# A two-round graph network with a row normalisation: first blocks reordered, target rows multiplied by a count

### What is the reference?

```python
def gnn(h, src, dst):                      # x: 100000 x 128, 25000 edges sorted by dst
    has_msg = (segment_sum(ones, dst) > 0)[:, None]
    for t in range(2):
        m = concat([h[src], h[dst]], -1) @ W_msg[t].T + b_msg[t]
        agg = segment_sum(m, dst)
        gi = agg @ W_ih[t].T + b_ih[t]
        gh = h @ W_hh[t].T + b_hh[t]
        r = sigmoid(ir + hr); z = sigmoid(iz + hz)
        n = tanh(inn + r * hn)
        h = where(has_msg, (1 - z) * n + z * h, h)
    return h
out = layernorm(x + gnn(x, src, dst), eps=1e-5)
```

### Which lines change?

`deg_d` and `deg_rep` hold 16-bit unsigned counts, and round 1 too multiplies its target rows by them instead of scanning. The count rows are loaded for all 98 steps. The gates of step 0 and of step 49 are issued ahead of the transposes of the next block. In round 2 `back(g - 1)` lies within the gates of g, and final rows, their statistics and roots are taken a block sooner. In the preparation the first statistics move behind the bias rows, and parts of the weights' and indices' work change places and PSUM banks.

```diff
-        deg_d = nc.dram_tensor("deg_d", [1, EP], F32, kind="Internal").ap()
+        deg_d = nc.dram_tensor("deg_d", [1, EP], U16, kind="Internal").ap()
-        deg_rep = [sb(f"deg_rep{k}", [P, SLOTS]) for k in range(2)]
+        deg_rep = [sb(f"deg_rep{k}", [P, SLOTS], U16) for k in range(2)]
@@ sync: same_load, deg_load
-                    if g - 2 < NB:
-                        sp.wait_ge(scanned, g - 1)
+            def deg_load(g):
+                b, k = g % NB, g % 2
+                if g >= 2:
+                    sp.wait_ge(scanned, g - 1)
+                sp.dma_start(deg_rep[k][:, :], deg_d[:, cols(b)].broadcast_to([P, SLOTS])).then_inc(deg_in[k], 16)
             def row_load(g):
                 same_load(g)
+                deg_load(g)
                 degl_load(g)
@@ sync: first stores and loads
+            list_store(deg_out, deg_d[0], u_deg)
             list_store(deg_out, rows_d[1], b_hi)
             list_store(deg_out, rows_d[2], b_lo)
-            sp.wait_ge(deg_out, 4 * 16)
-            degl_load(0)
-            degl_load(1)
+            sp.wait_ge(deg_out, 6 * 16)
+            for g in range(2):
+                deg_load(g)
+                degl_load(g)
             spill(0)
-            list_store(deg_out, deg_d[0], f_deg)
@@ tensor: preparation
+            pe.wait_ge(w_copied, 2)
+            mult_msg(0, 0, psZ)
             pe.wait_ge(idx_f, 1)
...
             last.then_inc(idx_t, 1)
+            mult_msg(0, 1, psN)
...
-            mult_msg(0, 0, psZ)
-            mult_msg(0, 1, psN)
@@ tensor: turn_dst, gates, main loop
-                    pe.wait_ge(scanned, b)
                 nc.tensor.matmul(psI[:, :], WD[t][:, n_], dhT[v][:, :], start=False, stop=True).then_inc(i_done, 1)
+                if t == 1 and b >= 1:
+                    back(g - 1)
                 nc.tensor.matmul(psZ[:, :], WH[t][:, P:2 * P], h, start=False, stop=False)
...
+            gates(0)
             for g in range(2 * NB):
                 if g + 1 < NB:
                     turn_src(g + 1)
                     turn_dst(g + 1)
-                elif NB < g + 1 < 2 * NB:
+                elif NB + 1 < g + 1 < 2 * NB:
                     turn_src(g + 1)
                 if g == NB:
                     pe.wait_ge(w_taken, 5)
-                gates(g)
+                if g >= 1:
+                    gates(g)
+                if g == NB:
+                    turn_src(g + 1)
...
-                if g >= 1 and g != NB:
+                if 1 <= g < NB:
                     back(g - 1)
@@ scalar, round 1
-                if b + 1 < NB:
+                if 1 <= b < LAST:
                     evac_h(b + 1)
...
-                if b >= 1:
+                if b == 0:
+                    evac_h(1)
+                else:
                     evac_rows(b - 1)
@@ scalar, round 2
-                if b >= 4:
-                    f_apply(b - 4)
+                if b >= 3:
+                    f_apply(b - 3)
@@ vector: preparation
-            piece_stats([(s, j) for s in range(EARLY) for j in range(SUB // 2)])
             dve.wait_ge(lists_in, LISTS * 16)
...
-            def scan_dst(b):
-                v = b % 2
-                dve.wait_ge(hT_ready, b + 1)
-                if b >= 1:
-                    dve.wait_ge(scanned, b)
-                nc.vector.tensor_tensor_scan(dhT[v][:, :], same[v][:, :], psD[:, :],
-                                             dhT[1 - v][:, SLOTS - 1:SLOTS] if b >= 1 else 0.0,
-                                             ALU.mult, ALU.add).then_inc(scanned, 1)
+            def times_deg(g):
+                t, b = divmod(g, NB)
+                v = g % 2
+                dve.wait_ge(deg_in[v], (g // 2 + 1) * 16)
+                if t == 0:
+                    dve.wait_ge(hT_ready, b + 1)
+                else:
+                    dve.wait_ge(updated, b + 1)
+                nc.vector.tensor_tensor(dhT[v][:, :], deg_rep[v][:, :], hT[v][:, :] if t == 0 else h1[:, cols(b)],
+                                        ALU.mult).then_inc(scanned, 1)
@@ vector, round 1
             scan_src(0)
-            scan_dst(0)
+            times_deg(0)
             bias_rows(0, 3).then_inc(w_ready, 1)
+            piece_stats([(s, j) for s in range(EARLY) for j in range(SUB // 2)])
             for b in range(NB):
                 if b >= 1:
                     update(b - 1)
-                if b + 1 < NB:
+                if 1 <= b < LAST:
                     scan_src(b + 1)
-                    scan_dst(b + 1)
+                    times_deg(b + 1)
...
                 h_minus_n(b)
+                if b == 0:
+                    scan_src(1)
+                    times_deg(1)
@@ vector, round 2
-                if b >= 2:
-                    final_row(b - 2)
-                    y_stats(b - 2)
...
-                if b >= 3 and b % 2 == 1:
-                    y_root(m, range(0, 6))
                 add_input(g)
-                if b >= 3 and b % 2 == 1:
-                    y_root(m, range(6, 12))
+                if b >= 1:
+                    final_row(b - 1)
+                    y_stats(b - 1)
...
                 h_minus_n(g)
+                if b == 0:
+                    scan_src(g + 1)
+                    times_deg(g + 1)
                 ln_stats(g, 7, None)
                 ln_roots(g)
+                if b >= 2 and b % 2 == 0:
+                    y_root((b - 2) // 2, range(ROOT_STEPS))
             update(2 * NB - 1)
-            for b in range(NB - 2, NB):
-                final_row(b)
-                y_stats(b)
-            y_root((NB - 3) // 2, range(ROOT_STEPS))
-            y_root((NB - 1) // 2, range(ROOT_STEPS), 1)
+            final_row(LAST)
+            y_stats(LAST)
+            y_root(LAST // 2, range(ROOT_STEPS), 1)
```

More of the change, by code:

```diff
@@ L27 @@
 I32 = mybir.dt.int32
+U16 = mybir.dt.uint16
 ALU = mybir.AluOpType
@@ L48, in build @@
     assert FULL - P > 16 and (FULL - P) % 16 and C1 // 32 * 32 <= (FULL - P) // 16 * 16
-    assert SUBS - QUADS * QUAD == 2
+    assert SUBS - QUADS * QUAD == 2 and LAST % 2 == 0
     ROOT_STEPS = 12
@@ L148, in build @@
         b_same, b_hi, b_lo = (over_h1(P, BF16) for _ in range(3))
+        u_deg = over_h1(P, U16)
         wmsg_sb = [over_h1(2 * 2 * P).rearrange("p (c f) -> p c f", c=2) for _ in range(2)]
@@ L268, in unit_tiles, with idx_bank @@
             return range(u * UNIT, min(NT, (u + 1) * UNIT))
+        def idx_bank(k):
+            return psI[:, 0:2 * P] if k == 2 else psV[:, k * 2 * P:(k + 1) * 2 * P]
         def rank(c):
@@ L319, in degl_load @@
                                  rows_d[r:r + 1, cols(b)].broadcast_to([3, SLOTS])).then_inc(degl_in[d], 16)
+            def deg_load(g):
[3 more added lines that the diff above has]
+                sp.dma_start(deg_rep[k][:, :], deg_d[:, cols(b)].broadcast_to([P, SLOTS])).then_inc(deg_in[k], 16)
             def row_load(g):
                 same_load(g)
+                deg_load(g)
                 degl_load(g)
-            def deg_load(b):
-                k = b % 2
-                if b >= 2:
-                    sp.wait_ge(scanned, NB + b - 1)
-                sp.dma_start(deg_rep[k][:, :], deg_d[:, cols(b)].broadcast_to([P, SLOTS])).then_inc(deg_in[k], 16)
             def src_load(u):
@@ L407, in _ @@
             rows_store(NB - 1)
-            sp.wait_ge(deg_out, 6 * 16)
-            deg_load(0)
-            deg_load(1)
             def xd_load(b):
@@ L425, in _ @@
                     row_load(NB + b + 2)
-                    deg_load(b + 2)
                     xd_load(b + 2)
@@ L530, in _ @@
                 for c in range(2):
-                    to = (psZ, psN, psI)[k]
-                    last = nc.tensor.transpose(to[:, c * P:(c + 1) * P], f[:, c * P:(c + 1) * P], ident)
+                    last = nc.tensor.transpose(idx_bank(k)[:, c * P:(c + 1) * P], f[:, c * P:(c + 1) * P], ident)
             last.then_inc(idx_t, 1)
+            mult_msg(0, 1, psN)
             pe.wait_ge(ends_ready, 1)
@@ L536, in _ @@
                 for c in range(2):
-                    last = nc.tensor.matmul(psV[0:1, (2 * k + c) * P:(2 * k + c + 1) * P],
+                    last = nc.tensor.matmul(psS[0:1, (2 * k + c) * P:(2 * k + c + 1) * P],
                                             f[:, c * P + P - 1:c * P + P], ident, start=True, stop=True)
             last.then_inc(ends_row, 1)
-            pe.wait_ge(idx_ready, 1)
             pe.wait_ge(bm_ready, 1)
-            pe.wait_ge(w_copied, 2)
-            mult_msg(0, 0, psZ)
-            mult_msg(0, 1, psN)
+            pe.wait_ge(w_copied, 3)
+            mult_bias(0, psR)
             pe.wait_ge(carry_row, 1)
@@ L549, in _ @@
             last.then_inc(carry_in, 1)
-            mult_bias(0, psI)
             def turn_src(g):
@@ L678, in _ @@
             turn_dst(0)
-            pe.wait_ge(w_taken, 2)
-            pe.wait_ge(w_copied, 3)
+            pe.wait_ge(w_taken, 3)
+            gates(0)
             for g in range(2 * NB):
@@ L841, in _ @@
```

(31 more changed lines are left out.)

### What did one profiled run look like?

How to read it: one execution, slowest core, us unless ns; L and a number is a source line. 1 busy time by engine, 2 the same in 40 slices (tenths; PEclk the granted TensorE clock), 3 DMA queues, 4 the chain that set the end, 5 groups by cost and what they waited for, 6 DMA issues and landing times.

```text
span 1127.7 us, 15476 instructions
## 1 busy us (share of the span) xinstructions
PE 1036.9 (92%) x3895; PEld 506.1 (45%) x3895; DVE 890.4 (79%) x2171; ACT 762.6 (68%) x1904; POOL 783.0 (69%) x791
## 2 busy tenths in 40 slices
PE   4899999999999999999949999999999999999990
PEld 2444445544454444444414445444544454444440
DVE  6799988888879889788945877777777777877871
ACT  1486787899978989799856755555555555554341
POOL 5777777777777777763027277777777777777765
PEclk9899999999999999999978999999999999999995
DMA  6799889999898999989766544454444444444310
GB/s 190 232 314 300 305 289 321 304 353 341 298 343 294 345 328 319 308 313 333 263 228 194 185 137 137 132 138 120 137 134 133 127 138 132 139 116 117 114 48 31
DMA packets 118173, 246.09 MB, mean 218 GB/s; under 512 B 24762, under 2 KB 49193, under 8 KB 118084
## 3 DMA queue, kind: packets, MB, share of 16 engines
q1 hardware_dynamic: 89764, 193.51, 50.6%
q0 software_dynamic: 25088, 49.87, 15.8%
q10 hardware_dynamic: 3232, 1.72, 0.6%
HBM read 143.64 MB, written 102.93 MB: 219 GB/s over the span
## 4 chain that ended last, share of the span: by engine, by line
PE 43%; DVE 20%; ACT 19%; issue 8%; POOL 4%; DMA 3%; SPq 1%; DVEq 0%; ACTq 0%; POOLq 0%
ACT lnbuf L767 10%; DVE st L875 5%; PE psN L599 5%; PE psR L582 4%; PE psI L600 4%; PE psR L584 4%; PE psI L601 4%; PE psR L586 4%; PE psZ L604 4%; PE psZ L603 4%; PE psZ L602 4%; PE psV L632 2%; DVE aT L969 2%; POOL srcbuf L444 2%; PE psS L558 2%
## 5 line engine op out<-in xcount | busy, mean ns | idle before, releaser
L767 ACT ACTIVATE lnbuf<-lnbuf,small 128x128 f32<-128x128 f32 (+1 forms) x784 | 321.7, 488 | 9.7 <-DVE small L1035 8.8
L444 POOL DMA_INDIRECT srcbuf<-h_rows,pos x196 | 192.9, 984 | 125.9 <-DMA h_rows<-rows 61.4
L476 POOL DMA_INDIRECT out_rows<-h,idx x196 | 201.3, 1027 | 80.0 <-issue 58.2
L444 POOL DMA_INDIRECT srcbuf<-in_x,idx x192 | 191.3, 997 | 68.6 <-issue 58.0
L444 POOL DMA_INDIRECT dstbuf<-in_x,idx x192 | 188.3, 981 | 58.5 <-issue 55.5
L753 ACT ACTIVATE rn<-rn,bias 128x512 f32<-128x512 f32 x98 | 70.8, 722 | 145.0 <-DVE rn L998 144.9
L875 DVE BATCH_NORM_STATS2 st<-lnbuf 128x6 f32<-128x256 f32 x392 | 147.4, 418 | 8.9 <-DMA lnbuf<-in_x 8.9
L741 ACT ACTIVATE rn<-psR,bias 128x512 f32<-128x512 f32 x98 | 66.7, 681 | 105.5 <-PE psR L590 104.7
L969 DVE TENSOR_TENSOR_SCAN aT<-same,aT,psS 128x512 f32<-128x512 bf16 x96 | 122.1, 1272 | 4.1 <-PE psS L558 4.1
L1012 DVE TENSOR_TENSOR dd<-zz,dd 128x512 f32<-128x512 f32 x98 | 67.9, 693 | 72.3 <-ACT zz L748 71.2
L601 PE MATMUL psI<-dhT,WD 128*128 128x512 f32 x196 | 102.4, 605 | 0.0
(11 more groups left out here) (192 smaller groups left out, 1851.3 us busy)
## 6 DMA issues: line engine op xcount, KB each, us to landing
lnbuf<-in_x SPq DMA_DIRECT2D x97, 512.0 KB, 7.0
out_rows<-lnbuf SPq DMA_DIRECT2D x97, 512.0 KB, 6.2
same<-rows_d SPq DMA_DIRECT2D x98, 128.0 KB
h_rows<-srcbuf SPq DMA_DIRECT2D x49, 256.0 KB, 4.5
xd_spill<-dstbuf SPq DMA_DIRECT2D x49, 256.0 KB, 4.9
h_rows<-rows SPq DMA_DIRECT2D x49, 256.0 KB
deg_rep<-deg_d SPq DMA_DIRECT2D x49, 256.0 KB, 3.4
dstbuf<-xd_spill SPq DMA_DIRECT2D x49, 256.0 KB, 2.8
```

The lines of the kernel that those rows point to most:

```text
L444: nc.gpsimd.indirect_dma_start(out=buf[:, tcol(t)], out_offset=None, in_=rows_of, in_offset=bass.IndirectOffsetOnAxis(ap=index(t), axis=0) ...
L476: nc.gpsimd.indirect_dma_start(out=out, out_offset=bass.IndirectOffsetOnAxis(ap=idx[:, 2, c:c + 1], axis=0), in_=h1[:, tcol(c)], in_offset ...
L767: last = nc.scalar.activation(lnbuf[s % LN_RING][0:n, r, :], lnbuf[s % LN_RING][0:n, r, :], ACT.Identity, bias=small[v][0:n, 4, c:c + 1], ...
```

### What were the times without the change?

| | |
|---|---|
| time, median of 3 runs | 1130.59 us (1128.98 to 1130.69) |
| profiled execution: its time, its span | 1129.45 us, 1127.7 us |
| TensorE (PE) busy | 1036.9 us, 92% |
| VectorE (DVE) busy | 890.4 us, 79% |
| ScalarE (ACT) busy | 762.6 us, 68% |
| GpSimd (POOL) busy | 783.0 us, 69% |
| TensorE busy from 0 to 20 and 20 to 40 us | 6.36, 13.94 us |
| TensorE busy from 575 to 590 and 590 to 605 us | 1.77, 10.29 us |
| TensorE busy from 1000 to 1096 us; after 1100 us | 96.00; 0.00 us |

### What did the forecast say?

The prediction took TensorE to bound nearly the whole span (1036.9 of 1127.7 us busy). Gains where it stands, 3 us at the start, 4 at the turn, 5 at the end and 7 in round 1, sum to 19: 1112 us, range 1102 to 1122.

### Did it help?

Faster: a run takes 1.5% less time than it did.

The changed kernel takes 1111.93 us (median of 4 runs, 1110.88 to 1113.53) against 1129.78 us for the kernel before (4 runs beside it): ratio 0.9851, 95% interval 0.9834 to 0.9867, some 17 to 18 us or 1.5% faster. The profiled execution has a span of 1109.7 us against 1127.7.

A forecast was written before the change was run, and what follows sets the result against it.

The forecast's parts named there:

- the start: Preparation up to the first gates: statistics move behind the bias, gates skip the second block's rows; 3 us won.
- the turn of the rounds: First gates of round 2: the 5.9 us gap behind their transposes goes, about 1.4 us comes back; net 4 us.
- the end: After the last matmul: the pair before the last can be normalised some 2.5 us after it; 5 us won.
- round 1: Target scan becomes a product, 0.6 us less VectorE per block; 0.4 us off 21 TensorE waits gives 8, counted as 7.
- the frame: Whole span: TensorE, busy 1036.9 of 1127.7 us, bounds it; its matmuls stay, so gains lie where it stands.
- the scan that is now late: Turn of the rounds: the transposes after next wait for this scan, giving back about 1.4 us of 5.9.
- The step on the indices: Start: VectorE's 2.74 us of row statistics, done before it makes the indices, move behind the bias.
- the price of the count rows: Start: the first target product needs the counts written and read back; set against the gain, no separate size.
- The rival that was feared: Round 1: 6.4 MB of count loads cost 20 us, VectorE gains nothing, about 1139 us; slower by over 0.2%: 0.06.

### Why was the prediction right?

The forecast was 1112 us, faster by some 18.6; measured were 1111.93 and a gain of 18.0 us between the profiled spans. It added four terms, places where TensorE stands (3 us at the start, 4 at the turn of the rounds, 5 at the end, 7 in round 1), and took nothing off TensorE's work. TensorE's busy time stayed (1036.9 and 1037.3 us), so the frame held.

**The main cause is round 1, 7.4 us of the 18.0; 7 were forecast.** The target rows' scan (1254 ns per block on VectorE) became a product of 667 ns. Round 1's stretch took 521.20 us in place of 528.60, and 520.0 and 522.6 us in two more profiles of the same round 1. VectorE stands in a loop with ScalarE: it makes tanh's input, tanh comes ahead of the sigmoid of z on ScalarE, and TensorE can't start the next z until that sigmoid has read the old one. So a saving on VectorE, which is busy for about 87% of this stretch, shows as less waiting of TensorE: 17.6 us of it before in round 1, 10.1 after. The forecast took 0.4 us off each of 21 such waits; what came is that 7 of round 1's 20 went and the others stayed about as long (0.88 us on average, then 0.78), so the size held better than its working. With the scan alone put back, and the two waits that it needs, TensorE's wait was 19.2 us and the kernel took 1122.2 us. That VectorE's time alone does this was shown by making the product a second time into an unused tile: 1124.59 us without any of the scan's waits. That run cost more than the scan: the second product is the longer of the two (0.67 against 0.59 us per block), and behind some waits TensorE ran at a lower granted clock, in round 2 as well, where 4.4 us were lost without an edit.

The page "DVE: opcode table, instruction layouts, handler registers and perf-mode slots" of the Trainium skill (section 6, Feedback) says that the built-in scan feeds its result back and runs at half throughput. The trace agrees roughly: 1254 against 667 ns is a factor of 1.88.

**The 16-bit counts gave VectorE nothing.** Round 2 made the same product before: 665 ns with 32-bit counts, 664 with 16-bit ones. The Trainium skill's page "VectorE: DVE Perf Modes" (What auto-detection actually checks) gives an operation on two tensors its doubled rate only if every tensor is 16-bit. Here the other two are 32-bit, and the trace agrees. What the format does is halve each load, from 256 to 128 KB, so that the whole kernel moves 246 MB as before although round 1 loads the counts too.

**The turn of the rounds: 5.0 us, 4 were forecast.** The gap of 5.9 us between the first transposes of round 2 and their gates, the wait for a gather that those gates don't need, went entirely. The forecast put 1.4 us for the scan that is now late; TensorE waited 0.8 us for it. With this part alone put back the kernel took 1118.43 us, with 5.65 us of waiting for the second gather.

**The end: 5.2 us, 5 were forecast.** GpSimd issued the last twelve scatters 1.29 us apart in both kernels; what moved is the start of the normalisation ahead of them, from 7.6 to 2.3 us after the last gates. The forecast said 2.5. With this part alone put back it came 8.1 us after them and the kernel took 1118.24 us. The earlier results have a small price that the forecast left out: they are transposed back within the gates, and once in round 2 TensorE waits 2.84 us there for VectorE's update. It stands 3.5 us in the rest of round 2 against 1.5 before, and that stretch is 0.9 us longer.

**The start was the mis-sized term: 0.8 us, 3 were forecast.** The step on the indices held: the first gather that needs them started at 16.01 us in place of 18.97. The first gates began 11 us sooner (21.44 in place of 32.70 us). But the price of the count rows was put too low: VectorE stood 4.85 us for the count rows, which are stored to memory and read back, and the bias rows behind the product were late with it; TensorE stood 4.42 and 2.21 us for these two. Matmuls after that wait ran at the lower granted clock (0.50 and 0.52 of full speed from 28.4 to 38 us); the kernel before had a shorter such stretch (0.50 from 32.6 to 36 us). The second block's gates came at 44.21 us, 0.8 sooner, and in two other profiles of the same start at 44.62 and 45.33 us, so that it is open whether the start gained anything. With the scan for the first block alone, which needs no counts, they came at 42.16 us, bounded by the gather of the third block: 2.9 us ahead of the kernel before, about what was forecast. Yet the whole kernel took 1110.92 us, within the noise of the changed one, so what a faster start is worth stays open.

**The rival that was feared: 6.4 MB more of loads in round 1, up to 20 us.** No cost can be told. Without 47 of these loads the kernel took 1112.47 us in place of 1111.93, and round 1 520.68 us in place of 521.20. The engines' busy share rose from 0.91 to 0.94 with the change, and in round 1 from the second step on TensorE waited for none of these transfers.

The errors partly cancel: 2 us too many at the start against 1 too few at the turn and about 1 in and behind round 1; the rest of round 2 gave 0.9 us back. The sum was better than its terms, and that is luck. The single terms are also less sure than the sum: put back one at a time, scan, turn and end cost 10.3, 6.5 and 6.3 us, 23.1 together against a gain of 17.9. The stretches that were altered account for 8.4, 5.0 and 5.8 us in the profiles; the rest lies in stretches that, but for 0.7 us, no edit touched. Why all three runs came out longer there is open.

### What carries over to other kernels?

When one engine is busy for over 90% and a change takes nothing from it, cut the trace at its events and price each place where it stands; four such places added up here to within a microsecond, in part because errors cancelled. An instruction made shorter on another engine is worth what it takes out of the bottleneck's waits: 0.59 us in each of 48 blocks are 28 us of VectorE's instructions, and 7.4 us of the kernel. Ordering work behind a value that goes through memory, as the first product behind the count rows, can eat an earlier start.

### What did the runs show of the hardware?

A DMA busy share of 0.94 was no sign that the transfers bound anything: 47 loads of 128 KB more or less moved round 1 by 0.5 us, less than it varies between profiles of kernels with the same round 1 (520.0 to 522.6 us).

Short waits of TensorE can cost more than their length. In the run with the product made twice, a wait of 2.48 us in round 1 was followed by 5.9 us at a granted clock of 0.50 (116.64 to 122.5 us), and the 1884 matmuls of that round were busy for 514.35 us in place of 509.74. In the changed kernel the clock was 1.00 ahead of the wait of 4.42 us at the start and 0.50 behind it, 1.2 GHz of 2.4. The length of a wait alone doesn't tell: behind a wait of 2.84 us in the changed kernel's round 2 the clock stayed at 1.00.
